# Rounds of weighted values ahead of their slot's maximum units, in a two-layer attention kernel

**Trace summary.** One profiled execution on the slowest core, in us unless ns is written; L12 is line 12 of the kernel. 1 busy time (PEld: TensorE's weight loads), 2 busy tenths in 40 slices (PEclk: granted clock), 3 DMA queues, 4 the chain that ended last, 5 costly groups with the idle time before them and its releaser, 6 DMA issues. The chain is left out here.

```text
span 384.9 us, 4513 instructions
## 1 busy us (share of the span) xinstructions
PE 297.3 (77%) x1435; PEld 174.0 (45%) x1435; DVE 255.2 (66%) x599; ACT 183.7 (48%) x297; POOL 125.7 (33%) x264
## 2 busy tenths in 40 slices
PE   0878699999899866984000698779989989999885
PEld 0555454544433244431000685466555755544434
DVE  3768655896964687779989657774597593434504
ACT  1581246456466545669282410335545546563222
POOL 8698252433050301840302045044065105030210
PEclk9988559999999999996555599687999999999989
DMA  8702002020000000000000001202002000000003
GB/s 235 291 1 83 9 0 88 3 89 8 2 7 1 2 0 1 3 0 0 0 0 0 0 25 58 83 7 84 7 0 90 9 1 9 1 0 2 0 0 109
DMA packets 9686, 12.54 MB, mean 33 GB/s; under 512 B 896, under 2 KB 5376, under 8 KB 9664
## 3 DMA queue, kind: packets, MB, share of 16 engines
q1 hardware_dynamic: 9232, 11.80, 8.6%
q10 hardware_dynamic: 432, 0.47, 0.6%
HBM read 4.27 MB, written 1.05 MB: 14 GB/s over the span
## 5 line engine op out<-in xcount | busy, mean ns | idle before, releaser
L1137 DVE TENSOR_REDUCE sb_nm<-ps_top 128x2 f32<-128x308 f32 (+1 forms) x240 | 101.8, 481 | 45.4 <-PE ps_top L840 30.9
L680 ACT ACTIVATE sb_pr<-ps_score 128x512 f32<-128x512 f32 (+1 forms) x160 | 90.6, 585 | 81.6 <-PE ps_score L871 37.3
L840 PE MATMUL ps_top<-sb_Kd,sb_Q 128*128 128x308 f32 (+1 forms) x240 | 83.7, 402 | 12.2 <-DVE sb_nm L1137 7.7
L840 PEld LDWEIGHTS ps_top<-sb_Kd,sb_Q 128*128 128x128 f32 x240 | 49.5, 213 | 36.7 <-DVE sb_nm L1137 24.4
L868 PE MATMUL ps_score<-sb_Q,sb_Kd 128*128 128x512 f32 x128 | 62.7, 501 | 3.7 <-ACT sb_pr L680 2.0
L553 POOL TENSOR_SCALAR sb_var<-sb_mv 128x4 f32<-128x4 f32 x16 | 3.9, 241 | 176.2 <-DVE sb_mv L1100 176.1
L868 PEld LDWEIGHTS ps_score<-sb_Q,sb_Kd 128*128 128x128 f32 x128 | 25.3, 200 | 38.2 <-ACT sb_pr L680 29.0
L900 PE MATMUL ps_pv<-sb_pr,sb_V 128*32 128x512 f32 x256 | 34.1, 605 | 0.0
L956 PE MATMUL ps_misc<-sb_consts,sb_amx 128*128 128x128 f32 x10 | 3.3, 426 | 30.3 <-DVE sb_amx L1198 28.2
L819 PE MATMUL ps_misc<-sb_consts,sb_xn 128*128 128x128 f32 x64 | 12.4, 327 | 16.8 <-DVE sb_xn L1112 10.4
L570 POOL TENSOR_SCALAR sb_xn<-sb_xr,sb_nmean,sb_rstd 128x128 f32<-128x128 f32 x52 | 23.1, 456 | 1.4
(11 more groups left out here) (158 smaller groups left out, 527.0 us busy)
## 6 DMA issues: line engine op xcount, KB each, us to landing
sb_Q<-sb_qh SPq DMA_DIRECT2D x16, 256.0 KB, 2.3
sb_Q<-sb_ql SPq DMA_DIRECT2D x8, 256.0 KB, 2.3
sb_xr<-x SPq DMA_DIRECT2D x4, 256.0 KB, 7.0
out<-sb_xr SPq DMA_DIRECT2D x4, 256.0 KB, 2.4
sb_wsb<-w SPq DMA_DIRECT2D x1, 704.0 KB, 7.8
sb_wf<-wffn SPq DMA_DIRECT2D x1, 576.0 KB, 7.4
sb_wkr<-wkr SPq DMA_DIRECT2D x2, 256.0 KB, 7.0
sb_Q<-sb_nmT SPq DMA_DIRECT2D x16, 32.0 KB
```

What stands on the lines that cost most here:

```text
L680: act.activation(pr[:, k % PRING, q0:T], score[k % SRING][:, q0:T], ACT.Exp, scale=SCALE).then_inc(exp_r, 1)
L840: ins = pe.matmul(cols, Q4[n % 3][:, g, P * qt:P * qt + P], Kd[n % 3][:, g, j:j + heads, 0:keys], start=True, stop=not masked, skip_group_ ...
L1137: dve.tensor_reduce(nm[:, qt, h0:h0 + heads], top[k % MRING][:, 0:keys * heads].rearrange("p (h k) -> p h k", h=heads), AX.X, ALU.max, neg ...
```

**Timings so far.**

| | before |
|---|---|
| time, median of 2 runs (lowest to highest) | 388.43 us (385.49 to 391.37) |
| the profiled execution's own time | 387.02 us |
| its span | 384.9 us |
| TensorE matmul busy | 297.3 us (77%) |
| TensorE weight load busy | 174.0 us (45%) |
| VectorE busy | 255.2 us (66%) |
| ScalarE busy | 183.7 us (48%) |
| GpSimd busy | 125.7 us (33%) |
| mean granted TensorE clock | 0.884 |

**Computes.**

```python
def _xattn_ref(query, key, value, Wq, bq, Wk, bk, Wv, bv, Wo, bo):   # 16 heads of 8
    q = (query @ Wq.T + bq).reshape(B, T, H, D).transpose(0, 2, 1, 3)
    k = (key @ Wk.T + bk).reshape(B, S, H, D).transpose(0, 2, 1, 3)
    v = (value @ Wv.T + bv).reshape(B, S, H, D).transpose(0, 2, 1, 3)
    scores = jnp.einsum('bhtd,bhsd->bhts', q, k) / np.sqrt(D)
    scores = scores + causal          # the second layer only
    attn = jax.nn.softmax(scores, axis=-1)
    out = jnp.einsum('bhts,bhsd->bhtd', attn, v)
    return out.transpose(0, 2, 1, 3).reshape(B, T, E) @ Wo.T + bo

x = x + jnp.tanh(g_xattn[0]) * _L0_xattn_ref(_layernorm(x), ctx, ctx, ...)
x = x + jnp.tanh(g_ffn[0]) * _L0_ffn_ref(_layernorm(x), ...)
x = x + jnp.tanh(g_xattn[1]) * _L1_xattn_ref(_layernorm(x), ctx, ctx, ...)
x = x + jnp.tanh(g_ffn[1]) * _L1_ffn_ref(_layernorm(x), ...)
```

**Modification.** At a slot with a round, TensorE issues the slot's score, then the round; the slot's maximum units wait until the next slot's score has been issued (longer if that slot has a round too). The plan's other entries keep their place behind the rounds and units of their slot. The orders of VectorE, ScalarE, GpSimd and the DMA queues are not changed.

```diff
             for layer in range(2):
+                kept = []
                 for i in range(-1, B + 1):
                     for slot in range(SLOTS):
                         if 0 <= i < B and slot < TILES:
                             scores(layer, i, slot)
-                        for b, u in units_at(layer, i, slot):
-                            scores_for_top(layer, b, u)
+                        rounds = [(what, b) for what, b in planned(PE_PLAN, layer, i, slot) if what.startswith(("round", "tail"))]
+                        for what, b in rounds:
+                            weigh(layer, b, int(what[5]) if what.startswith("round") else 4 + int(what[4]))
+                        units = kept + list(units_at(layer, i, slot))
+                        kept = units if rounds else []
+                        if not rounds:
+                            for b, u in units:
+                                scores_for_top(layer, b, u)
                         for what, b in planned(PE_PLAN, layer, i, slot):
                             if what in ("pre", "post"):
                                 turn_normed(what, layer, b)
...
-                            elif what.startswith("round"):
-                                weigh(layer, b, int(what[5]))
-                            elif what.startswith("tail"):
-                                weigh(layer, b, 4 + int(what[4]))
                             elif what.startswith("state"):
                                 state(b, int(what[5]))
-                            else:
+                            elif what.startswith("step"):
                                 step(b, int(what[4]))
```

**Predicted.** The prediction took a loop of TensorE, VectorE and ScalarE to bound the kernel, at VectorE's pace between rounds. 2.4 plus 3.6 minus 1 made plus 5 us, taken as 3 after absorption: 390.5 us, range 384 to 397.5.

**After the run.** New time over old: 1.0153, so slower.

| | before | after |
|---|---|---|
| time, median of all runs (lowest to highest) | 388.2 us of 26 (382.89 to 391.37) | 391.78 us of 27 (389.82 to 395.65) |
| ratio, 95% interval | | 1.0153 (1.0123 to 1.0183) |
| the profiled execution's own time | 387.02 us | 393.93 us |
| its span | 384.9 us | 391.8 us |
| TensorE matmul busy | 297.3 us | 301.3 us |

The change made the kernel slower by one to one and a half per cent. The lowest run of after, 389.82 us, still lies above the median of before. The profiled execution of after took 393.93 us, 2.2 more than the median, so its span is not compared as a whole.

A forecast was written before the change was run, and what follows sets the result against it.

The forecast's parts named there:

- Tail round 1 costs 0.8 to 1.0 us, four times, 3.6 us: At tail round 1, VectorE's two transposes begin after the round: 0.8 to 1.0 us lost four times, 3.6 us.
- The gap at rounds grows by the score in front, 0.2 us: Where VectorE bounds, a round's own score is no longer hidden under reductions; VectorE's gap grows about 0.2 us per round.
- Twelve such rounds cost 2.4 us: At rounds 0 and 1 of three samples in two layers, 12 times 0.2 us is lost, 2.4 us.
- Round 3 gains 1 us: At round 3 VectorE is starved; the next score passes two units, 0.26 us earlier for ScalarE: 4 times, minus 1 us.
- At tail round 0 nothing: At tail round 0 VectorE has the statistics of a norm to do, so no loss is counted.
- 2 of the 5 us absorbed: TensorE's waits for the norm's values and for exps absorb some of the plus 5 us sum, leaving 3 us.
- The strongest way to the other side: Scores leave earlier at 24 rounds, ending ScalarE's bounding starvation: 24 times 0.3 us lost, 381 us; over 2% faster, 0.05.

**Why the prediction was right, and which of its steps were not.**

The prediction said 390.5 us, 3 us above before. The change measured 391.78 us, 3.6 us more by the medians of all runs, and +1.5% (1.2 to 1.8%), or 5.9 us, by the ratio. Its main step was right; two smaller ones were not, and the clock, which it did not count, had a share in the size. In what follows, a unit is one maximum unit (a matmul of TensorE that VectorE reduces), and a round is eight matmuls that weigh values; tail rounds 0 and 1 are the last two of a sample.

**The main cause**, shown by experiment: at tail round 1 the slot's reductions come after the round, and VectorE's two transposes of the value sums (1.30 us) stand behind them in its order. They used to run without a gap behind the reductions, beside TensorE's round and the score after it; now VectorE is idle there for 1.15 us, and the transposes hold up the next maximum units. With that one round put back (4 of the 24 moved) the kernel took 386.95 us, 4.8 us less than with the whole change (the kernel before, timed beside each, took 388.77 and 388.2). With that round alone moved it took 390.58 us, 1.1% more than before by the ratio. With the whole change but the transposes ahead of that slot's reductions it took 387.48 us, no difference from before (ratio 0.998 to 1.006), while that same order in the kernel before gained nothing (1.0009, 0.9966 to 1.0052).

**Tail round 1 costs 0.8 to 1.0 us, four times, 3.6 us**: right in place and kind; that the size agrees is in part luck. In the traces, the four stretches from one sample's copy of the maxima to the next that hold these rounds took 101.21 us with the change and 97.55 us with tail round 1 put back, 3.7 us less; moved alone it measured 4.2 us by the ratio (2.1 to 6.2) and 2.8 us by the medians. But the four places did not cost the same: in layer 0 it was 0.4 and 2.0 us, in layer 1 nothing and 1.2 us. The 2.0 us hold a fall of the clock that the prediction did not have; one round alone took 0.87 us longer by it.

**The gap at rounds grows by the score in front, 0.2 us**: shown at round 1, 0.91 to 1.14 us. **Twelve such rounds cost 2.4 us**: this step was too high. With rounds 0 and 1 alone moved the kernel took 1.1 us more by the medians and 0.45% (0 to 0.9%), 1.7 us, by the ratio; in the four stretches, which hold eight of the twelve, they cost nothing (96.19 us for 96.26). The other four lie where the clock goes up and down in every trace. The gap is real, but the step left out what round 0 gives back: put ahead of its units, it runs while VectorE divides, where TensorE used to wait 1.23 us for a bank in layer 0's third sample; that stretch became 0.33 us shorter with these rounds alone moved.

**Round 3 gains 1 us**: this step failed, by the traces. The prediction put it that VectorE is starved there and the next score passes two units, to ScalarE's benefit. The score did start earlier, 1.43 us for 1.71 after the one before it. But VectorE used to reduce those two units while TensorE ran the round; now all eight come after it. With round 3 alone moved, the two such stretches of layer 0 grew by 0.52 and 0.48 us and those of layer 1 by 0.03 and 0.02; the times show no difference (ratio 0.993 to 1.002), and do not rule the gain out. A score that was early was worth nothing here; that it is because the two units that lost the round's cover are what the next steps wait for is argued, not shown.

**At tail round 0 nothing, and 2 of the 5 us absorbed**: tail round 0 was not moved alone. With all but tail round 1 moved, the four stretches are 1.3 us longer than before; round 3 accounts for 1.0, rounds 0 and 1 for -0.1, and 0.3 is left for tail round 0, too little to be told from nothing. The prediction took 2 us off its sum because TensorE's waits for the norm's values and for exps would absorb them. What the traces show taking some back is another wait, the one for VectorE's division, which the moved round 0 covers; how much the two named waits absorb is not shown. That the sum of 3 us comes near 3.6 thus owes something to errors that cancel: the moves other than tail round 1, put at plus 1.4 us, cost 1.3 in the stretches and nothing in the time, and the clock added what was not in the sum.

**The strongest way to the other side**, that scores leaving earlier end ScalarE's starvation: it did not happen. ScalarE's wait for these scores is 37.1 us from 45 to 145 us, for 34.3 before.

**Not in the sum: the clock.** In both traces in which tail round 1 was moved and the transposes stood behind its slot's reductions, the granted clock fell from 1.00 (2.4 GHz) to 0.50 (1.2 GHz) in the third sample of layer 0, and the round behind took 1.94 us for 1.07; in the six other traces it stayed full there. With tail round 1 alone moved TensorE had waited 1.17 and 1.23 us and was busy for 0.83 and 1.08 us of the two stretches of 2 us ahead of the fall. With the whole change it had one wait of over a microsecond, 1.18 us, and was busy for 1.11 and 1.42 us of the two stretches of 2 us at whose end the clock fell; the kernel before, with a wait of 1.23 us there and 1.27 and 1.50 us busy, kept its clock, so what tipped it in the changed kernel is not shown. The Trainium skill's "TensorE: Matmul & The Clock Gate", section "What's actually happening", says "the default state is throttled, and activity releases the throttle"; that agrees with the fall behind idle time, but the three traces above show no clear line.

What stays open: with tail round 1 put back, the kernel was 0.3% faster than before (interval just clear of 1), but its four stretches are 1.3 us longer. Those of the kernel before with the transposes first are 1.3 us longer too, at an unchanged time. The trace with tail round 1 put back gains elsewhere: 2.5 us between the last copy of the maxima in layer 0 and the first in layer 1 (134.40 us for 136.87), and 1.4 us in layer 1's first stretch (22.66 for 24.02). There the clock goes up and down in every trace and differs from one to the next, and one profile each does not settle whether that is the kernel or chance.

**What to carry to other kernels.**

When work moves in one engine's order, look at what stands behind it in the other engines' orders: moving a producer past a long instruction also moves everything that its consumer has queued after it. A long instruction on one engine is cheap only while the others have something ready to cover it; where it can't be avoided, put work that is already ready (here the transposes) in front of the work that is late. If a reorder needs a partner change on the consumer's side, try both alone as well as together.

**What the runs showed of the hardware.**

The clock can fall in the middle of a dense loop. With tail round 1 alone moved, TensorE was busy for 0.83 and 1.08 us of two successive stretches of 2 us in layer 0's third sample; the granted clock was 0.65 and 0.50 in the next two, and eight matmuls of a round took 1.94 us instead of 1.06. With the whole change and the transposes first, it was busy for 1.64 and 2.00 us in the same place and the clock stayed at 1.00. Between these the traces show no clear line: the clock fell at the end of 1.11, then 1.42 us busy with the whole change, and stayed full with 1.27, then 1.50, in the kernel before, and with 1.09, then 1.69, where round 3 alone was moved.

With tail round 1 alone moved the clock fell in both layers, and from sample 1's copy of the maxima to sample 2's in layer 1 it took 26.59 us; with the whole change the clock held in layer 1 and the same stretch took 24.89, for 23.78 before. So the same four moved rounds cost one or nearly three microseconds in that stretch. Part of that difference is the clock (the round there took 1.94 us) and part the wait for the division, 1.14 us, which the moved round 0 covers only in the whole change.
